# A gated graph network on one core: the u product and both gates accumulate in one double-buffered PSUM tensor

### Which function is being tuned?

```python
# x: (64, 128, 256); adj is used as in_mat and as out_mat; 3 steps
h = x
for _ in range(3):
    a_in = einsum('nm,bmd->bnd', adj, h)
    a_out = einsum('nm,bmd->bnd', adj, h)
    av = concatenate([a_in, a_out], axis=-1)
    z = sigmoid(av @ w3_w.T + w3_b + h @ u3_w.T + u3_b)
    r = sigmoid(av @ w4_w.T + w4_b + h @ u3_w.T + u3_b)
    hv = tanh(av @ w5_w.T + w5_b + (r * h) @ u5_w.T + u5_b)
    h = (1.0 - z) * h + z * hv
out = layernorm(x + h)
```

### Which lines change?

u, W4 a and later (W3 - W4) a are accumulated in the same PSUM tensor, of which there are two, used in turn by even and odd frames. After u + W4 a ScalarE takes the sigmoid for r out of it into SBUF. The z gate then adds (W3 - W4) a to what is there, which leaves u + W3 a. ScalarE's two copies of u and VectorE's two additions of u per frame are gone. TensorE's order in a frame is r, value, z. The z gate waits for r instead of for the copy of u. ScalarE splits r h before it takes the sigmoid of z. In the first frame the weights are prepared in the order U3, W4, W5, W3, U5, W4's sum is subtracted from W3's, and W3 and U5 are transposed after the value product.

```diff
...
         hT_lo = sb("hT_lo", [P, C, ROWS], F32R)
         aT_hi = sb("aT_hi", [P, C, ROWS], F32R)
         aT_lo = sb("aT_lo", [P, C, ROWS], F32R)
-        u_sb = sb("u_sb", [P, C, ROWS])
+        r_sb = sb("r_sb", [P, C, ROWS])
         rh = sb("rh", [P, C, ROWS])
         rh_hi = sb("rh_hi", [P, C, ROWS], F32R)
         rh_lo = sb("rh_lo", [P, C, ROWS], F32R)
         dz = sb("dz", [P, C, ROWS])
-        ps_v, ps_uz, ps_a, ps_r = ps("ps_v"), ps("ps_uz"), ps("ps_a"), ps("ps_r")
+        ps_v, ps_a = ps("ps_v"), ps("ps_a")
+        ps_g = [ps(f"ps_g{k}") for k in range(2)]
         def f32(t):
             return t.bitcast(F32)
...
         a_ready = sem("a_ready")
         a_hi_ready = sem("a_hi_ready")
         a_lo_ready = sem("a_lo_ready")
-        u_ready = sem("u_ready")
-        u_copied = sem("u_copied")
         rpre_ready = sem("rpre_ready")
-        rsum_ready = sem("rsum_ready")
         r_ready = sem("r_ready")
         zpre_ready = sem("zpre_ready")
         z_ready = sem("z_ready")
...
         def frame_before(i, j):
             return (i, j - 1) if j > 0 else (i - 1, FR - 1)
+        def two_before(i, j):
+            return (i, j - 2) if j >= 2 else (i - 1, j - 2 + FR)
+
         def h_of(j):
             return xT[j] if j < SLOTS else hT[j % SLOTS]
-        PREPARED = (U3, W4, W3, U5, W5)
-        wt_bank = {U3: ps_r[:, 0, :], W4: ps_v[:, 0, :], W3: ps_v[:, 1, :], W5: ps_a[:, 0, :], U5: ps_a[:, 1, :]}
-        adj_bank = ps_r[:, 1, 0:N]
-        bias_bank = ps_r[:, 1, N:N + 5 * C]
+        PREPARED = (U3, W4, W5, W3, U5)
+        SUMMED = {W4: 1, W5: 2, W3: 4}
+        wt_bank = {U3: ps_g[1][:, 0, :], W4: ps_v[:, 0, :], W5: ps_v[:, 1, :], W3: ps_a[:, 0, :], U5: ps_a[:, 1, :]}
+        adj_bank = ps_g[1][:, 1, 0:N]
+        bias_bank = ps_g[1][:, 1, N:N + 5 * C]
         block = ctx.enter_context(nc.Block())
...
             sp.dma_start(adj_in[:, :], adj).then_inc(adj_loaded, DMA)
             load_rows(0, 0)
             load_blocks(0, 0)
-            for k in (W4, W3, W5):
+            for k in (W4, W5, W3):
                 sp.dma_start(wide[k][:, :, :],
                              wide_in[k].rearrange("(c p) i -> p c i", p=P)).then_inc(w_loaded[k], DMA)
                 if k == W4:
...
                 for oc in range(C):
                     if between and oc == C - 1:
                         between(W4)
-                    dense(ps_uz, U3, oc, hT_hi, hT_lo, True, True).then_inc(u_ready, 1)
-
-            def first_half(i, j):
+                    dense(ps_g[j % 2], U3, oc, hT_hi, hT_lo, True, False)
+
+            def first_half(i, j, carry):
                 aggregate(i, j)
-                pe.wait_ge(z_ready, C * frames(*frame_before(i, j)))
+                if carry or j >= 2:
+                    pe.wait_ge(z_ready, C * frames(*two_before(i, j)))
                 u_product(i, j)
             def gate_r(i, j):
...
                 pe.wait_ge(a_hi_ready, 2 * frames(i, j))
                 pe.wait_ge(a_lo_ready, 2 * frames(i, j))
                 for oc in range(C):
-                    dense(ps_r, W4, oc, aT_hi, aT_lo, True, True).then_inc(rpre_ready, 1)
+                    dense(ps_g[j % 2], W4, oc, aT_hi, aT_lo, False, True).then_inc(rpre_ready, 1)
             def gate_z(i, j):
                 for oc in range(C):
-                    pe.wait_ge(u_copied, C * frames(i, j) - 1 + oc)
-                    dense(ps_uz, W3, oc, aT_hi, aT_lo, False, True).then_inc(zpre_ready, 1)
+                    pe.wait_ge(r_ready, C * frames(i, j) - 1 + oc)
+                    dense(ps_g[j % 2], W3, oc, aT_hi, aT_lo, False, True).then_inc(zpre_ready, 1)
             def value(i, j, carry):
...
             def second_half(i, j, carry):
                 gate_r(i, j)
+                value(i, j, carry)
                 gate_z(i, j)
-                value(i, j, carry)
             def candidate(i, j):
...
                     pe.wait_ge(w_loaded[k], DMA)
                     src = square[k - U3]
                 else:
-                    pe.wait_ge(wsum_ready, (W4, W3, W5).index(k) + 1)
+                    pe.wait_ge(wsum_ready, SUMMED[k])
                     src = wsum[k]
                 dst = wt_bank[k].rearrange("p (c o) -> p c o", c=C)
                 for kc in range(C):
...
                 pe.wait_ge(bias_loaded, 5 * DMA)
                 nc.tensor.transpose(bias_bank, bias_rows[:, :],
                                     ident[0:5 * C, 0:5 * C]).then_inc(bias_transposed, 1)
-                transpose_weight(W3)
-                transpose_weight(U5)
+                transpose_weight(W5)
                 weight_ready(W4)
                 pe.wait_ge(bias_copied, 1)
                 gate_r(0, 0)
-                transpose_weight(W5)
+                weight_ready(W5)
+                value(0, 0, False)
+                transpose_weight(W3)
+                transpose_weight(U5)
                 weight_ready(W3)
                 gate_z(0, 0)
-                weight_ready(W5)
-                value(0, 0, False)
                 weight_ready(U5)
-                first_half(0, 1)
+                first_half(0, 1, False)
                 candidate(0, 0)
                 for j in range(1, FR):
                     second_half(0, j, False)
                     if j < FR - 1:
-                        first_half(0, j + 1)
+                        first_half(0, j + 1, False)
                         candidate(0, j)
             first_round()
             with pe.Fori(1, ROUNDS) as i:
-                first_half(i, 0)
+                first_half(i, 0, True)
                 candidate(i - 1, FR - 1)
                 for j in range(FR):
                     second_half(i, j, True)
                     if j < FR - 1:
-                        first_half(i, j + 1)
+                        first_half(i, j + 1, True)
                         candidate(i, j)
...
                 pe.wait_ge(h_ready, C * frames(last, FR - 2) - 1 + c)
                 output(SLOTS - 2, c, ps_a)
             candidate(last, FR - 1)
+            pe.wait_ge(z_ready, C * frames(last, FR - 2))
             for c in range(C):
                 pe.wait_ge(h_ready, C * frames(last, FR - 1) - 1 + c)
-                output(SLOTS - 1, c, ps_r)
+                output(SLOTS - 1, c, ps_g[0])
         @block.scalar
...
                 for hf in range(2):
                     a_high(i, j, hf)
-                copy_u(i, j)
             def a_high(i, j, hf):
                 act.wait_ge(a_ready, 2 * frames(i, j) - 1 + hf)
...
                 else:
                     act.wait_ge(h_ready, C * frames(i, j - SLOTS) - 1 + c)
                 nc.scalar.copy(hT_hi[:, c, :], h_of(j)[:, c, :]).then_inc(hT_hi_ready, 1)
-
-            def copy_u(i, j):
-                for oc in range(C):
-                    act.wait_ge(u_ready, C * frames(i, j) - 1 + oc)
-                    nc.scalar.copy(u_sb[:, oc, :], ps_uz[:, oc, :]).then_inc(u_copied, 1)
             def tanh_v(i, j):
                 for oc in range(C):
...
                 for oc in range(C):
                     if following:
                         h_high(*following, oc)
-                    act.wait_ge(rsum_ready, C * frames(i, j) - 1 + oc)
-                    nc.scalar.activation(ps_r[:, oc, :], ps_r[:, oc, :], ACT.Sigmoid,
+                    act.wait_ge(rpre_ready, C * frames(i, j) - 1 + oc)
+                    nc.scalar.activation(r_sb[:, oc, :], ps_g[j % 2][:, oc, :], ACT.Sigmoid,
                                          bias=bias[:, BR, oc:oc + 1]).then_inc(r_ready, 1)
+                for oc in range(C):
+                    act.wait_ge(rh_ready, C * frames(i, j) - 1 + oc)
+                    nc.scalar.copy(rh_hi[:, oc, :], rh[:, oc, :]).then_inc(rh_hi_ready, 1)
                 for oc in range(C):
                     act.wait_ge(zpre_ready, C * frames(i, j) - 1 + oc)
                     if (carry or j >= 2) and oc == 0:
                         act.wait_ge(zd_ready, C * frames(i, j - 2))
-                    nc.scalar.activation(z[j % 2][:, oc, :], ps_uz[:, oc, :], ACT.Sigmoid,
+                    nc.scalar.activation(z[j % 2][:, oc, :], ps_g[j % 2][:, oc, :], ACT.Sigmoid,
                                          bias=bias[:, BZ, oc:oc + 1]).then_inc(z_ready, 1)
-                    act.wait_ge(rh_ready, C * frames(i, j) - 1 + oc)
-                    nc.scalar.copy(rh_hi[:, oc, :], rh[:, oc, :]).then_inc(rh_hi_ready, 1)
                 if following:
                     split_first_half(*following)
...
             for c in range(C):
                 h_high(0, 0, c)
             weight_high(W4)
-            copy_u(0, 0)
             act.wait_ge(bias_transposed, 1)
             nc.scalar.copy(bias_in[:, :, :], bias_bank.rearrange("p (n c) -> p n c", c=C)).then_inc(bias_copied, 1)
+            weight_high(W5)
             weight_high(W3)
             weight_high(U5)
-            weight_high(W5)
             act.wait_ge(bias_ready, 3)
             for j in range(FR - 1):
...
```

(30 more changed lines are left out.)

### What does the profiler show before the change?

The page is one execution under the profiler, slowest core; times in us unless marked ns, Lnnn a source line. Parts: engine busy times, 40 slices in busy tenths (PEclk is TensorE's granted clock), DMA queues, the critical chain, the costliest instruction groups (busy, mean ns, idle before and its releaser), DMA issues.

```text
span 770.7 us, 10988 instructions
## 1 busy us (share of the span) xinstructions
PE 754.1 (98%) x3722; PEld 638.0 (83%) x3722; DVE 612.2 (79%) x969; ACT 439.4 (57%) x745; POOL 67.4 (9%) x91
## 2 busy tenths in 40 slices
PE   8999999999999999999999999999999999999994
PEld 7888888888888888888788888888878888888883
DVE  4786688869987778787879776888789967888785
ACT  3555555556666555555667655555567655555564
POOL 0000012100010011110110001120000000211003
PEclk9999999999999999999999999999999999999997
DMA  9612632122364372222255336221225622221223
GB/s 200 131 29 33 106 74 35 29 42 40 51 127 111 69 133 36 38 36 36 36 115 117 75 70 116 38 38 30 38 38 115 138 62 38 32 33 31 42 38 110
DMA packets 285236, 52.18 MB, mean 68 GB/s; under 512 B 267386, under 2 KB 284420, under 8 KB 285188
## 3 DMA queue, kind: packets, MB, share of 16 engines
q1 hardware_dynamic: 284916, 51.24, 35.8%
q10 hardware_dynamic: 272, 0.26, 0.1%
HBM read 18.95 MB, written 8.39 MB: 35 GB/s over the span
## 4 chain that ended last, share of the span: by engine, by line
PE 95%; DVE 2%; issue 1%; DMA 1%; ACT 1%; POOL 0%; ACTq 0%; SPq 0%; POOLq 0%; DVEq 0%
PE ps_a L353 11%; PE ps_uz L328 11%; PE ps_uz L329 11%; PE ps_uz L330 11%; PE ps_v L329 11%; PE ps_v L328 11%; PE ps_v L330 11%; PE ps_r L329 6%; PE ps_r L328 6%; PE ps_r L330 6%; DMA x_in<-in_x 1%; PE ps_uz L426 0%; DVE dz L647 0%; DVE hT L657 0%; DVE stats L757 0%
## 5 line engine op out<-in xcount | busy, mean ns | idle before, releaser
L642 DVE TENSOR_TENSOR dz<-ps_v,hT 128x512 f32<-128x512 f32 x64 | 44.2, 691 | 78.6 <-ACT ps_v L519 78.6
L519 ACT ACTIVATE ps_v<-ps_v,bias 128x512 f32<-128x512 f32 x96 | 63.6, 662 | 72.9 <-PE ps_v L330 72.9
L543 ACT ACTIVATE ps_r<-ps_r,bias 128x512 f32<-128x512 f32 x96 | 63.6, 662 | 71.1 <-DVE ps_r L663 70.2
L514 ACT COPY u_sb<-ps_uz 128x512 f32<-128x512 f32 x96 | 56.5, 589 | 73.5 <-PE ps_uz L330 73.5
L501 ACT CAST aT_hi<-ps_a 128x512 fp32r<-128x512 f32 x96 | 56.2, 586 | 66.9 <-PE ps_a L353 66.8
L328 PE MATMUL ps_uz<-hT_hi,wt_lo 128*128 128x512 f32 x192 | 79.0, 411 | 0.0
L552 ACT CAST rh_hi<-rh 128x512 fp32r<-128x512 f32 x96 | 59.7, 622 | 28.1 <-DVE rh L668 28.1
L329 PE MATMUL ps_uz<-hT_lo,wt_hi 128*128 128x512 f32 x192 | 75.0, 391 | 0.0
L330 PE MATMUL ps_uz<-hT_hi,wt_hi 128*128 128x512 f32 x192 | 74.9, 390 | 0.0
L328 PE MATMUL ps_uz<-aT_hi,wt_lo 128*128 128x512 f32 x192 | 74.8, 390 | 0.0
L328 PE MATMUL ps_r<-aT_hi,wt_lo 128*128 128x512 f32 x192 | 74.8, 389 | 0.0
(11 more groups left out here) (84 smaller groups left out, 1566.3 us busy)
## 6 DMA issues: line engine op xcount, KB each, us to landing
hn<-hb SPq DMA_DIRECT2D x736, 32.0 KB, 2.0
x_in<-in_x SPq DMA_DIRECT2D x16, 512.0 KB, 4.9
x_blk<-in_x SPq DMA_DIRECT2D x64, 128.0 KB, 3.8
out<-y SPq DMA_DIRECT2D x15, 512.0 KB, 3.0
wide<-in_L_gnn_w_w SPq DMA_DIRECT2D x3, 512.0 KB, 5.4
out<-y SPq DMA_DIRECT2D x2, 256.0 KB, 2.1
square<-in_L_gnn_u_w ACTq DMA_DIRECT2D x1, 256.0 KB, 3.3
square<-in_L_gnn_u_w SPq DMA_DIRECT2D x1, 256.0 KB, 5.8
```

The lines of the kernel that those rows point to most:

```text
L514: nc.scalar.copy(u_sb[:, oc, :], ps_uz[:, oc, :]).then_inc(u_copied, 1)
L519: nc.scalar.activation(ps_v[:, oc, :], ps_v[:, oc, :], ACT.Tanh, bias=bias[:, BV, oc:oc + 1]).then_inc(v_ready, 1)
L543: nc.scalar.activation(ps_r[:, oc, :], ps_r[:, oc, :], ACT.Sigmoid, bias=bias[:, BR, oc:oc + 1]).then_inc(r_ready, 1)
L642: nc.vector.tensor_tensor(dz[:, c, :], ps_v[:, c, :], h_of(j)[:, c, :], ALU.subtract).then_inc(d_ready, 1)
```

### How fast was the old version?

| what | value |
|---|---|
| time, median of 3 runs | 772.73 us (771.94 to 774.45) |
| span of the profiled execution | 770.7 us |
| TensorE matmul busy | 754.1 us, 98% |
| TensorE weight load busy | 638.0 us, 83% |
| VectorE busy | 612.2 us, 79% |
| ScalarE busy | 439.4 us, 57% |
| GpSimd busy | 67.4 us, 9% |
| share of TensorE in the chain that ended last | 95% |

### Faster or slower?

Slower: a run takes 0.81% more time than it did.

| | before | after |
|---|---|---|
| time, median of 4 runs | 772.38 us (771.94 to 774.45) | 779.33 us (778.52 to 779.51) |
| ratio, 95% interval | 1 | 1.0081 [1.0066, 1.0097] |
| span of the profiled execution | 770.7 us | 777.6 us |
| TensorE busy | 754.1 us | 755.8 us |
| VectorE busy | 612.2 us | 563.7 us |

What follows compares the result with a forecast made beforehand. TensorE was taken to bound the kernel, busy 64.00 of 64 us inside the rounds. The terms gave 772.7 + 4.2 - 0.9 = 776.0 us; with possible clock loss the forecast was 776.3 us, range 773.9 to 779.0 us.

Steps and rivals of the forecast that it cites:

- The wait at the start: First frame, z gate of frame (0, 0) waiting for r's sigmoid, ending near 27.9 us with TensorE idle: adds 4.2 us.
- The clock behind the wait: After the first frame's stall: if the idle time costs TensorE clock too, 1 to 3 us are added.
- The frames keep their pace: All 48 frames: removed work ran beside TensorE, and r needs one 0.66 us sigmoid, covered by the 2.7 us value product.
- 0.9 us given back in the last frame: End of the kernel: without two additions of 0.69 us, VectorE's chain to the last v - h starts about 0.9 us sooner.

### Why was the prediction right in its direction and main term, and what it left out?

**Main cause, shown.** The kernel got slower because in the very first frame the z gate had to wait for r; that and the lower clock behind the wait are 5.3 of the 6.9 us. The changed kernel transposes W3 and U5 only after the value product, and everything that r's sigmoid stands behind (two weight casts, two low parts, VectorE's transpose of the next x, one h cast) then ran with TensorE idle: 4.10 us without a matmul. With the two weights transposed before the value product and the x transposed ahead of their low parts, the kernel took 774.05 instead of 779.33 us.

**The wait at the start, put at 4.2 us: right.** It was 4.10 us, and the sigmoid ended at 27.68 us where 27.9 had been worked out. The prediction found it by following the chain of the first frame, not from busy shares.

**The clock behind the wait, put at 0 to 3 us and at 0.3 us in the likeliest case: real, mis-sized.** TensorE's windows in the kernel after (length, TensorE busy, granted clock, DMA share, GB/s):

```profile
24.00:26.00 2.00, 0.00 (x0) 1.00 1.18 156
...
28.00:29.00 1.00, 1.00 (x3) 0.50 1.07 169
29.00:30.00 1.00, 1.00 (x4) 0.50 1.00 164
30.00:31.00 1.00, 1.00 (x4) 0.64 0.48 74
31.00:32.00 1.00, 1.00 (x6) 1.00 0.66 98
```

The granted clock was still 1.00 in the first half of the wait and 0.50 when TensorE took up work again (1.2 instead of 2.4 GHz). The z gate took 4.2 us instead of 2.9, a cost of 1.3 us. With TensorE kept busy through the same wait the clock stayed at 1.00 and the z gate took 2.9 us.

**The frames keep their pace: right inside the rounds, wrong at their joint.** Inside, TensorE was 64.00 of 64 us busy as before. The prediction counted one sigmoid of 0.66 us behind r's product and checked only that r would be there before the z gate's matmuls were due, and so put the rounds at no loss. It didn't look at what else the new wait holds back. At the end of a round TensorE's program branches back, and in both traces the DMA view shows a packet of 16 KB on the instruction queue ahead of it. In the kernel before that packet moved at 377.73 us and the first aggregation of the next round started at 380.62, in the changed kernel at 384.27 and 387.10. Here is the changed kernel's packet, from the DMA view of 384.0 to 384.5 us in 40 slices (GB/s in each; the one that isn't idle is at 384.27 us), with its queue, and below it the same line of the kernel before from 377.5 to 378.0 us (the packet is the 1311 at 377.73 us; the rest is other traffic):

```profile
GB/s 0 0 0 0 0 0 0 0 0 0 0 0 0 0 0 0 0 0 0 0 0 1311 0 0 0 0 0 0 0 0 0 0 0 0 0 0 0 0 0 0
q8 instruction: 1, 0.02, 16.4%
...
GB/s 102 143 82 103 114 92 113 92 83 52 51 31 11 10 0 0 0 0 1311 0 0 0 0 0 0 0 0 0 0 0 0 0 0 0 0 10 72 72 92 61
```

Before, the packet moved 2.9 and 3.0 us before TensorE was through the matmuls that stand ahead of the branch, and no gap followed: matmuls already issued covered the fetch. In the changed kernel it moved only 1.9 and 2.0 us before that. The second half of the z gate, the last work ahead of the branch, now waits for r's second sigmoid, and in the last frame of a round ScalarE normalises an output for 2.07 us before it. The sigmoid ended at 383.09 us, the packet moved at 384.27, and TensorE ran out of issued matmuls 0.74 us before the fetch was through. With the normalisation moved behind r, and TensorE's program unchanged, the packet moved at 384.06 us, 2.9 us ahead of the aggregation at 387.00, and that gap was gone in both passes; the rounds took 186.8 and 186.7 instead of 187.8 and 187.6 us. By the times, moving the normalisation was worth 2.5 us in a kernel whose first frame was reordered (774.05 to 771.51 us). Two joints cost 2.2 us by the trace, 1.6 of them in this gap and 0.6 in a second one within the aggregation, whose lengthening stays unexplained. This term was missing, and with the clock's it carried the time to 779.3 us, just above the 779.0 at which the range ended.

The Trainium skill ("Runtime: NRT & Kernel Launch", Instruction fetch mechanics) says that a taken branch whose target is outside the pages held forces a fetch of the target page before execution can go on. The packet and the gap agree with it.

**0.9 us given back in the last frame: right.** From the first tanh of the last frame to the end the kernel before took 14.45 us (756.25 to 770.7), the changed one 13.57 (764.03 to 777.6). VectorE started the statistics of the output before last 4.55 us ahead of that tanh instead of 2.48, and even idled before the last v - h. The kernel before, then the changed one:

```profile
756.25 0.66 ACT L519 ACTIVATE ps_v<-ps_v,bias 128x512 f32<-128x512 f32 x1 [3.12 <-PE ps_v L330]
...
753.17 0.69 DVE L673 TENSOR_TENSOR rh_lo<-rh,rh_hi 128x512 fp32r<-128x512 f32 x1 [0.41 <-ACT rh_hi L552]
753.77 1.40 DVE L614 BATCH_NORM_STATS2 stats<-hn 128x6 f32<-128x256 f32 x4
```

```profile
764.03 0.66 ACT L517 ACTIVATE ps_v<-ps_v,bias 128x512 f32<-128x512 f32 x1 [1.56 <-PE ps_v L332]
...
758.26 1.29 DVE L665 TENSOR_TENSOR rh_lo<-rh,rh_hi 128x512 fp32r<-128x512 f32 x2
759.48 1.40 DVE L612 BATCH_NORM_STATS2 stats<-hn 128x6 f32<-128x256 f32 x4
...
764.16 0.25 DVE L753 BATCH_NORM_AGGREGATE meanvar<-stats 128x2 f32<-128x6 f32 x2
764.73 0.69 DVE L640 TENSOR_TENSOR dz<-ps_v,hT 128x512 f32<-128x512 f32 x1 [0.31 <-ACT ps_v L517]
```

In the kernel before the same operation started at 757.87 us without idle time, 1.62 us behind the start of its tanh; here it is 0.70 us. The prediction put this down to the two additions alone. They had cost about 1.2 us, but two waits for ScalarE's high parts of r h (0.42 and 0.41 us) are gone as well, because ScalarE now splits r h before the sigmoid of z. This was read from the traces; no run isolates it.

**The sum.** 4.1 (wait) + 1.3 (clock) + 0.2 (the rest of the first frame's lag of 5.6) + 2.2 (two joints) - 0.9 = 6.9 us, the difference of the two spans. With the first frame reordered and the normalisation moved, 771.51 us were measured, 0.13% under the kernel before [0.03% to 0.24%]. Part of that no edit accounts for: the gaps within its aggregations were 0.8 us shorter than before in its trace. So about 50 us of work less on each of two engines that were not the limit are worth 1 us here.

**What stays open.** The other gap at the joint, within the aggregation, was 1.4 to 1.9 us in the kernel before, in the changed one, in the one with the first frame reordered and in the one with the normalisation moved, and 1.2 and 0.9 us with both edits. It vanished when 44 transposes were added ahead of the loop, and the rounds took 2.3 and 1.9 us less. The DMA view has a second packet of 16 KB on the instruction queue in every kernel, 0.0 to 0.9 us behind the aggregation's first matmul. Where the gap exists it always lies behind the 12th of the 16 matmuls, and the 13th started 2.3 to 2.8 us after that packet. With the 44 transposes the packet is there too (0.56 and 0.58 us behind the first matmul), but the 16 matmuls run through. The likely reading is that the extra instructions moved the place where one page of TensorE's program ends and the next has to be fetched. The cause was not isolated: no run moved the program and nothing else.

### What carries over to other kernels?

Where one engine is full, taking work off the others gives time only at the ends, and a new dependency costs most where the pipeline is empty: walk the chain of the first frame, and prepare first what the earliest wait stands behind. Ask of each new wait also whether it is the last one before a loop's branch, because what an engine has already issued there must cover the fetch behind it. A filler that keeps an engine busy also lengthens its program; compare round times before its effect is put down to the clock.

### What did the runs show of the hardware?

- At the loop's branch, two passes in each of six kernels: in the seven passes with a gap ahead of the aggregation (0.1 us and more) its first matmul started 2.53 to 2.95 us after the packet on the instruction queue (2.83 and 2.75 us in the changed kernel). In the five without a gap the packet had moved 2.89 to 3.04 us ahead of that matmul (2.89 and 3.04 us in the kernel before). So in these kernels the fetch was hidden only where TensorE still had about 3 us of issued matmuls before it.
- TensorE's granted clock was 1.00 at the start of an idle stretch of 4.1 us and 0.50 after it; it was back at 1.00 about 3 us after work resumed at 27.83 us (start to start 0.43 us until 30.5 us, 0.23 us from 30.9 us).
- With 44 more transposes ahead of the loop two rounds were 4.1 us shorter in all (185.5 instead of 187.8 us, 185.7 instead of 187.6).
